# Differences of h from rows read back, on VectorE, and GpSimd's first norm split around the end terms

## What was changed

The steps of h are no longer taken on GpSimd, turned and evicted. SyncE reads h back from `h_scratch` with tokens on partitions, once in place (`dl`) and once shifted by one token (`hm`), and VectorE subtracts the two in one operation of 128x1024, at row 6, head 6 of the pair before (for the first pair, at tile 1). The second load's last token is read in place of the next, so that its difference is zero. `dl` now holds the columns of h in their stored order, and the products read it with a stride of 8 elements. The transposes, the two PSUM buffers' turns in the unit order and the two evictions a pair fall away. Apart from this, the second half of the first norm on GpSimd stands behind the end columns of row 2 instead of at the end of row 1.

```diff
@@ -156,8 +156,8 @@
-        dt = sb("dt", [P, 2, L])
-        dl = sb("dl", [P, 2, NJ, HEADS, 2 * D])
+        hm = sb("hm", [P, NJ, 2 * C])
+        dl = sb("dl", [P, 2, NJ, 2 * C])
...
@@ -341,6 +342,18 @@
+            def steps_in(i):
+
+                o = i * 2 * L * C
+                if i:
+                    sp.wait_ge(s_dl, i)
+                if i >= 2:
+                    sp.wait_ge(s_y, weighed(RES * (i - 1) - 1, "tile", 1))
+                sp.dma_start(dl[:, i % 2, :, :], bass.AP(hscr, o, [[2 * C, P], [P * 2 * C, NJ], [1, 2 * C]])).then_inc(s_hm, 16)
+                sp.dma_start(hm[0:P - 1, :, :], bass.AP(hscr, o + 2 * C, [[2 * C, P - 1], [P * 2 * C, NJ], [1, 2 * C]])).then_inc(s_hm, 16)
+                sp.dma_start(hm[P - 1:P, 0:NJ - 1, :], bass.AP(hscr, o + P * 2 * C, [[2 * C, 1], [P * 2 * C, NJ - 1], [1, 2 * C]])).then_inc(s_hm, 16)
+                sp.dma_start(hm[P - 1:P, NJ - 1, :], bass.AP(hscr, o + (L - 1) * 2 * C, [[2 * C, 1], [1, 2 * C]])).then_inc(s_hm, 16)
+
...
@@ -395,6 +408,7 @@
             grid_in(0)
+            steps_in(0)
             first_modulation_in(1)
...
@@ -412,6 +426,7 @@
                         grid_in(i + 1)
+                        steps_in(i + 1)
                     if r == 4:
...
@@ -590,17 +604,6 @@
-            def h_steps(i):
-
-                pool.wait_ge(s_ev, UNIT["ht", i, 1] + 1)
-                if i:
-                    pool.wait_ge(s_at, UNIT["dl", i - 1, 1] + 1)
-                q = i % 2
-                pool.tensor_tensor(rows(dt[:, 0, 0:1], [[RES, P], [1, RES - 1]]), rows(ht[:, q, 0, 0:1], [[1, P], [P, RES - 1]]),
-                                   rows(ht[:, q, 1, 0:1], [[1, P], [P, RES - 1]]), ALU.subtract)
-                pool.tensor_tensor(rows(dt[:, 0, RES - 1:RES], [[L, 2], [RES, HP - 1]]), rows(ht[:, q, RES - 1, 0:1], [[HP, 2], [1, HP - 1]]),
-                                   rows(ht[:, q, 0, 1:2], [[HP, 2], [1, HP - 1]]), ALU.subtract).then_inc(s_dt, 1)
-
...
@@ -622,7 +625,6 @@
-            h_steps(0)
...
@@ -632,14 +634,14 @@
+                    if r == 2 and more:
+                        first_norm(i + 1, 1)
                     if r == 0 and i >= 2:
                         scattered(i - 2, 5, R * HEADS)
                     if r == 1 and i:
                         new_x(last, 1)
                     if r == 1 and i >= 2:
                         scattered(i - 2, 7, R * HEADS)
-                    if r == 3 and more:
-                        h_steps(i + 1)
...
@@ -660,7 +662,6 @@
                         first_norm(i + 1, 0)
-                        first_norm(i + 1, 1)
                     if r == 2 and i:
...
@@ -736,11 +737,6 @@
-            def steps_turned(i, b):
-                act.wait_ge(s_at, UNIT["dl", i, b] + 1)
-                act.activation(dl[:, i % 2, :, :, D * b:D * b + D], ps_t[UNIT["dl", i, b] % 2][:, :].rearrange("p (j d h) -> p j h d", h=HEADS, d=D),
-                               ACT.Copy).then_inc(s_ev, 1)
-
...
@@ -942,14 +934,6 @@
-            def steps_turned(i, b):
-                if b == 0:
-                    pe.wait_ge(s_dt, i + 1)
-                bank = unit("dl", i, b)
-                for j in range(NJ):
-                    last = nc.tensor.transpose(bank[:, j * P:j * P + P], dt[:, b, j * P:j * P + P], ident[:, :])
-                last.then_inc(s_at, 1)
-
...
@@ -992,13 +976,13 @@
-                        pe.wait_ge(s_ev, UNIT["dl", R // RES, 1] + 1)
+                        pe.wait_ge(s_dl, R // RES + 1)
                     if R:
                         pe.wait_ge(s_yy, R)
                 for j in range(NJ):
                     for k in range(QUAD):
                         h = QUAD * g + k
-                        last = nc.tensor.matmul(ps_y[ROWS * k:ROWS * k + ROWS, g * P:g * P + P], dl[:, R // RES % 2, j, h, :],
+                        last = nc.tensor.matmul(ps_y[ROWS * k:ROWS * k + ROWS, g * P:g * P + P], rows(dl[:, R // RES % 2, j, h:h + 1], [[HEADS, 2 * D]]),
...
@@ -1255,6 +1235,10 @@
+            def h_steps(i):
+                dve.wait_ge(s_hm, 64 * (i + 1))
+                nc.vector.tensor_tensor(dl[:, i % 2, :, :], dl[:, i % 2, :, :], hm[:, :, :], ALU.subtract).then_inc(s_dl, 1)
+
...
@@ -1346,6 +1330,8 @@
                     binned(R + 2)
+                if T == 1:
+                    h_steps(0)
                 if more:
...
@@ -1357,6 +1343,8 @@
                         periods(i + 1)
+                    if (r, h) == (6, 6):
+                        h_steps(i + 1)
                 if i:
```

More of the change, by code:

```diff
@@ L43, in unit_order @@
 def unit_order():
-    order = [("ht", 0, 0), ("ht", 0, 1)] + [("ptt", 0, n) for n in range(4)] + [("count", 0), ("dl", 0, 0), ("dl", 0, 1)]
+    order = [("ht", 0, 0), ("ht", 0, 1)] + [("ptt", 0, n) for n in range(4)] + [("count", 0)]
     for T in range(NT):
@@ L58, in unit_order @@
         if h >= 6 and i + 1 < PAIRS:
-            order += {2: [("ht", i + 1, h - 6)], 4: [("ptt", i + 1, h - 6)], 5: [("ptt", i + 1, h - 4)], 6: [("dl", i + 1, h - 6)]}.get(r, [])
+            order += {2: [("ht", i + 1, h - 6)], 4: [("ptt", i + 1, h - 6)], 5: [("ptt", i + 1, h - 4)]}.get(r, [])
     return order + [("h2", PAIRS - 1, 0), ("h2", PAIRS - 1, 1)]
@@ L227, in build @@
         w3 = hgr[:, PAIRS % 2, :]
-        xt = dl[:, :, :, :, :].rearrange("p s j h k -> p (s j h k)")[:, 0:XRING * ROW].rearrange("p (s n) -> p s n", s=XRING)
+        xt = dl[:, :, :, :].rearrange("p s j n -> p (s j n)")[:, 0:XRING * ROW].rearrange("p (s n) -> p s n", s=XRING)
         zrow = att[:, :, :].rearrange("p a n -> p (a n)")[:, 0:EXPERTS * ROW].rearrange("p (e n) -> p e n", n=ROW)
@@ L252, in build @@
         s_in1, s_in2 = sem("first_inverse_ready"), sem("second_inverse_ready")
-        s_hst, s_hld, s_dt = sem("h_stored"), sem("h_loaded"), sem("h_steps_ready")
+        s_hst, s_hld, s_dl = sem("h_stored"), sem("h_loaded"), sem("h_steps_ready")
         s_wv, s_tanh, s_fa, s_par = sem("wave_biased"), sem("tanh_done"), sem("periods_ready"), sem("params_ready")
@@ L268, in build @@
         s_sd = sem("side_product")
+        s_hm = sem("h_rows_loaded")
         s_kept, s_m1, s_ch, s_pch = sem("pair_kept"), sem("first_modulation_loaded"), sem("dve_step"), sem("pool_step")
@@ L487, in _ @@
             pool.memset(pt[:, :, 21:22], 1.0)
-            pool.memset(dt[:, :, L - 1:L], 0.0)
             pool.memset(both[:, :, :], 0.0)
@@ L801, in _ @@
                 gap(T)
-            for b in range(2):
-                steps_turned(0, b)
             for T in range(NT):
@@ L835, in _ @@
                         params_turned(i + 1, h - 4)
-                    if r == 6 and h >= 6:
-                        steps_turned(i + 1, h - 6)
             copied(NR - 1)
```

## What the kernel has to compute

```python
h = layernorm(x) * (1 + ca) + sa
freq = 1 + sigmoid(wave0) * 15            # per token and head
phase = tanh(wave1) * freq
pos = clip(token + phase + freq * (tap - 15.5), 0, 511)
i0 = floor(pos); frac = pos - i0; i1 = min(i0 + 1, 511)
gathered = h[i0] + frac * (h[i1] - h[i0])
y = sum over taps of w[bin(tap)] * gathered    # w: h @ kernel_w.T + kernel_b
```

## Where the time went without the edit

| | before |
|---|---|
| median of three runs | 1407.41 us (1406.58 to 1408.74) |
| profiled execution, its own time | 1406.69 us |
| its span | 1404.9 us |
| mean granted TensorE clock | 0.926 of full |
| TensorE (PE) busy | 1161.4 us, 83% |
| VectorE (DVE) busy | 1033.9 us, 74% |
| ScalarE (ACT) busy | 931.7 us, 66% |
| GpSimd (POOL) busy | 721.6 us, 51% |
| one middle pair (300 to 421 us) | PE 112.50, DVE 109.11, ACT 97.46, POOL 72.72 of 121.00 us |
| DMA | 180.22 MB, 128 GB/s over the span |

### One profiled run, no edit

How to read it: one execution, slowest core, us unless ns; L and a number is a source line. 1 busy time by engine, 2 the same in 40 slices (tenths; PEclk the granted TensorE clock), 3 DMA queues, 4 the chain that set the end, 5 groups by cost and what they waited for, 6 DMA issues and landing times. The chain is left out here.

```text
span 1404.9 us, 34978 instructions
## 1 busy us (share of the span) xinstructions
PE 1161.4 (83%) x11339; PEld 787.2 (56%) x11339; DVE 1033.9 (74%) x2314; ACT 931.7 (66%) x1905; POOL 721.6 (51%) x914
## 2 busy tenths in 40 slices
PE   0579998998999899899989989999950799999940
PEld 0346665665766566566656656666640465655630
DVE  1379898997999899799989979999954333333336
ACT  0268887887888788788878878888830455555520
POOL 4245227457646745764674576455355454545430
PEclk7589999999999999999999999999985899999985
DMA  5345534645554464555446455554431362222237
GB/s 164 112 125 149 142 100 136 166 123 151 121 148 124 137 166 128 146 134 140 119 137 166 122 136 122 144 128 138 130 134 33 82 189 73 69 71 71 71 120 263
DMA packets 211040, 180.22 MB, mean 128 GB/s; under 512 B 147376, under 2 KB 181040, under 8 KB 209968
## 3 DMA queue, kind: packets, MB, share of 16 engines
q1 hardware_dynamic: 202192, 160.07, 42.2%
q0 software_dynamic: 8672, 17.92, 3.7%
HBM read 95.81 MB, written 82.12 MB: 127 GB/s over the span
## 5 line engine op out<-in xcount | busy, mean ns | idle before, releaser
L769 ACT ACTIVATE ee<-ps,f 128x512 f32<-128x512 f32 x512 | 354.1, 692 | 114.7 <-PE ps L968 111.2
L1284 DVE TENSOR_TENSOR aw<-dq,ks 128x520 f32<-128x520 int32 x512 | 421.1, 823 | 3.0 <-DMA ks<-k_scratch 3.0
L1274 DVE SCALAR_TENSOR_TENSOR dq<-ps,ee 128x512 int32<-128x512 f32 x512 | 349.8, 683 | 58.1 <-PE ps L973 55.4
L981 PE MATMUL ps<-ident,aw 128*128 128x128 f32 x2048 | 319.2, 279 | 26.2 <-ACT att L777 13.5
L981 PEld LDWEIGHTS ps<-ident,aw 128*128 128x128 f32 x2048 | 241.6, 142 | 174.2 <-DVE aw L1284 66.6
L777 ACT ACTIVATE att<-ps 128x512 f32<-128x512 f32 x512 | 309.8, 605 | 20.8 <-PE ps L981 20.6
L973 PE MATMUL ps<-cn,ptt 128*128 128x512 bf16 x512 | 197.4, 386 | 6.6 <-DVE dq L1274 5.5
L607 POOL COPY kn<-kn 128x256 f32<-128x256 f32 x64 | 25.4, 397 | 344.7 <-DVE kn L1264 339.7
L968 PE MATMUL ps<-cp,ptt 128*128 128x512 bf16 x512 | 199.5, 390 | 0.0
L699 POOL DMA_INDIRECT y_scratch<-aw,idu x135 | 129.2, 957 | 130.1 <-ACT aw L860 128.9
L576 POOL DMA_INDIRECT slot_scratch<-hrow,spotu x128 | 145.5, 1137 | 44.8 <-issue 33.7
(11 more groups left out here) (174 smaller groups left out, 1677.6 us busy)
## 6 DMA issues: line engine op xcount, KB each, us to landing
k_scratch<-kn SPq DMA_DIRECT2D x64, 512.0 KB, 3.8
ka<-e_scratch SPq DMA_DIRECT2D x64, 512.0 KB, 3.5
ks<-k_scratch SPq DMA_DIRECT2D x128, 130.0 KB
e_scratch<-kr SPq DMA_DIRECT2D x128, 126.0 KB, 3.8
dl<-slot_scratch SPq DMA_DIRECT2D x135, 65.0 KB, 1.9
att<-y_scratch SPq DMA_DIRECT2D x16, 512.0 KB, 5.2
xc<-in_x SPq DMA_DIRECT2D x8, 512.0 KB, 5.3
h_scratch<-hx SPq DMA_DIRECT2D x16, 256.0 KB, 4.2
```

The lines of the kernel that those rows point to most:

```text
L769: act.activation(ee[:, T % ERING, :], ps_p[T % 2][:, :], ACT.Relu, scale=f27[:, i % 2, r, h:h + 1]).then_inc(s_e, 1)
L981: last = nc.tensor.transpose(bank[:, j * P:j * P + P], aw[:, T % RING, o:o + P], ident[:, :])
L1274: nc.vector.scalar_tensor_tensor(dq[:, T % DRING, o:o + 512], ps_n[T % 2][:, :], SCALE, ee[:, T % ERING, :], ALU.mult, ALU.add).then_inc(s ...
L1284: nc.vector.tensor_tensor(aw[:, T % RING, :].rearrange("p (g k) -> p g k", k=8), dq[:, T % DRING, :].rearrange("p (g k) -> p g k", k=8), r ...
```

## A guess before measuring

Every engine was taken as tightly coupled in the middle pairs, TensorE busy about 112 of 121 us, VectorE about 109. The sum was 1407.4 - 18 + 2 - 1 = 1390 us, range 1381 to 1399.

## Measured

The kernel now needs 8.2% more time.

The changed kernel takes 1522.15 us (median, 1519.62 to 1527.34), where the kernel before, timed beside it, took 1406.81 us: the ratio is 1.0823, with a 95% interval of 1.0808 to 1.0838. It is 115 us slower.

What follows compares the result with a forecast made beforehand.

Steps and rivals of the forecast that it cites:

- The extra reads elsewhere go beside the work: Reads of h behind the start, in the loop: claimed to run beside the work, with no time added to the sum.
- I count -1 us: At the start: GpSimd reaches the padding of k about 3 us earlier, 1 MB of reads precedes the first edge stores; -1 us.
- TensorE's wait for the end columns shorter by 3.0 us in each of six pairs: Row 2 of a pair: the wait shrinks from 5.05 to 2.0 us, 6 x 3.0 = 18 us saved.
- the differences of h on VectorE, +2 us in the loop: Each pair: VectorE gains a 1.2 us subtraction, TensorE loses turns counted at 0.9 us; 7 x (1.2 - 0.9) = 2 us lost.
- The strongest way to the other side: Products' strided weights cost 0.14 us per 16 entries, 36 us for 4096, giving 1426 us; slower had chance 0.05.
- The forecast's zero for this term: Products' weights: the end products' 0.68 us on 16 entries and 1.08 for 32 fit without a price for the stride.

## Looking back

### Why the prediction was wrong

The prediction was 1390 us, from 18 us saved by the split of the first norm, 2 lost in the rest of the loop and 1 saved at the start. Measured were 1522.15 us.

**The main cause.** The load of the shifted rows over 127 partitions, 508 KB a pair, moves at the pace of a single DMA engine and holds SyncE's queue for 24 us, and the loads of `ks` (the tap weights that VectorE multiplies into every tile) behind it come up to 17 us after VectorE wants them. VectorE waited 109.9 us for `ks` and 30.2 us at the start for the shifted rows themselves. With that load cut into 112 and 15 partitions, everything else as in the change, the kernel took 1390.98 us, and these waits were 0.9 and 11.2 us. So the shape of this one load cost 131 us, of which the shorter waits of VectorE are 128. With half of its bytes still over 127 partitions it took 1429.34 us, and the block was 12.5 us. That one engine carried it is read from the DMA busy share while the queue was held, 0.08 at 25 GB/s, where one of 16 is 0.06. The Trainium skill states the rule, in "DMA: Bandwidth & Descriptors", section "Why a DMA increments its semaphore by 16 and not by 1": the number of engines for a DMA issued from SyncE is the largest number up to 16 that divides the sizes of the slowest dimension on both sides, and 127 partitions give 1. By that rule, 112 give 16 and 15 give 15. The trace agrees as far as it shows: the busy share is near that of one engine with 127, and the block is gone with the cut.

**The step that failed: "The extra reads elsewhere go beside the work".** The prediction put the reads behind the start at nothing and gave no reason; of their size it named only the 1 MB at the start, and of their shape nothing. The diff shows the shape: `hm[0:P - 1]`. Of the 131 us, this step is the part behind the start, where VectorE waited 109.9 us for `ks` and 0.9 us with the load cut in two. The data itself was never late in the loop: VectorE waited for the shifted rows (`hm`) only once, at the start, for 30.2 us. What was late was other data of the same queue. The step also left out the order of the queue: the new loads stand ahead of the loads of `ks`. The prediction went through VectorE, TensorE, ScalarE and GpSimd, and not through SyncE, whose queue is an engine in order like the rest.

**The start, "I count -1 us": wrong.** The 1 MB of reads was seen to lie ahead of the first edge stores, but at tile 1 VectorE stands in order behind that data. It waited 30.2 us there, and 11.2 us with the load cut in two. With the cut, the first output product comes 168.0 - 164.5 = 3.5 us later than with the split alone.

**The split, TensorE's wait for the end columns shorter by 3.0 us in each of six pairs, 18 us in all: the right mechanism, with one term missing.** Alone it took the kernel to 1384.59 us, 22.1 us faster. The wait fell from 5.05 to 2.49 us in the pair that was read, by 2.6 and not 3.0 us. What was missing is TensorE's clock: in the kernel before, it was granted at 0.50 in the 4 us behind that wait, where it was 1.00 with the split. Such a fall costs 1.9 us, read from the one pair of five that had it behind a wait of 2.5 us with the split alone: 120.78 us against 118.9 us of its neighbours. The shorter wait and the kept clock make up the 22.1 us together. Inside the slow kernel the wait of the end columns is short too, 2.5 us at the longest, but the gain was hidden under the loss.

**The rest of the change, the differences of h on VectorE, +2 us in the loop: about right as a sum, with one term too small.** With the load cut, this part costs 1390.98 - 1384.59 = 6.4 us; the two profiled executions are 4.1 us apart. Of these, 3.5 us come before the first output product and 0.9 us between the first and the last (850.4 against 851.3 us). The kernel with the split alone lost 1.9 us in one pair to the clock and the one with the load cut in two did not, so like for like it is nearer 2.8 us. VectorE's subtraction was put at 1.2 us, from an addition of that size in the last stretch, where GpSimd computes nothing. It takes 1.23 us at the start and 2.05 us in the loop.

**The strongest way to the other side, the stride of the weights at 0.14 us for 16 entries: it did not happen.** The weight loads went from a median of 110 to 138 ns, but the products lost little by it: in the kernel with the load cut in two they are busy for 142.7 us in all, where they were 138.4 us before, 4.3 us more and not 36. The forecast's zero for this term was a little too low. So a slower outcome was weighed for a reason worth 4.3 us, at 1426 us, and the real one was not among those weighed.

**The kernel with the load cut in two lands on the forecast, 1390.98 against 1390 us, by luck.** The split gave 4 us more than was reckoned, and the start cost about 3.5 us where 1 was to be saved; the two misses cancel.

### What to carry to other kernels

Read every new DMA by its shape before its bytes: how many partitions it has, and whether a large number up to 16 divides it. Here 127 partitions, a prime number, cost 131 us, and cutting them into 112 and 15 gave that back. Then ask what stands behind it in the same queue, because the wait appears at another operation, on other data, and the instruction with the long issue may be the innocent one behind the slow one. Price a wait of TensorE with the slower work behind it, here 1.9 us behind one of 5.05 us, and not by its length alone. When a diff has two parts, run each alone: here one gave 22 us and the other took 138, and the sum told neither.

### What the runs showed of the hardware

The issue of a DMA held SyncE's queue for about as long as the DMA before it needed for its bytes. The 508 KB load over 127 partitions was itself issued in 0.36 us, and the block fell on the next issue, whichever it was: 24.07 us on a 3 KB load in the changed kernel, 24.79 us on the loads of `ks` with that 3 KB load left out. With 254 KB over 127 partitions it was 12.54 us. How much may be queued before the next issue has to wait was not measured.

The subtraction of 128x1024 with both inputs in SBUF took longer when GpSimd worked beside it. The kernel with the load cut in two has it alone at the start and beside GpSimd in the loop:

```profile
77.18 1.23 DVE L1241 TENSOR_TENSOR dl<-dl,hm 128x1024 f32<-128x1024 f32 x1 [11.16 <-DMA hm<-h_scratch]
...
889.36 2.04 DVE L1241 TENSOR_TENSOR dl<-dl,hm 128x1024 f32<-128x1024 f32 x1
```

```profile
888.86 1.47 POOL L618 TENSOR_TENSOR kd<-kn 128x504 f32<-128x504 f32 x1
```

GpSimd's operation reaches 888.86 + 1.47 = 890.33 us, so it overlaps the first 0.97 us of the subtraction, and that comes out 0.81 us longer, nearly as if VectorE had stood while GpSimd worked. All seven subtractions of the loop overlap the same operation by the same length and take 2.04 to 2.05 us, so no other overlap was measured. The Trainium skill says in "GPSIMD Engine Reference", section "Key points", that GpSimd shares its SBUF interfaces with VectorE and contends with VectorE instructions that have two SBUF inputs; this row agrees.

A stop of TensorE also cost time after it ended. In the changed kernel, in the last 8 us of a stop of 13.54 us its granted clock was 0.50, the lower of its two levels, 1.2 GHz, and so it was in the first 4 us after work began again; the first group of four turns took 1.12 us, where a group of four at the full clock takes 0.60 to 0.66 us. In the kernel before, the granted clock was 0.50 in the 4 us behind each of the six waits for the end columns in the loop, 4.34 to 5.06 us long. Behind the waits of 2.5 us that the split left, it happened once in five: the granted clock was 0.59 in the 4 us behind that one wait, and the stretch of this pair took 120.78 us, where its neighbours took 118.9 us. Why the clock fell at this one is open.
